# In every second block of the attention layer, a fourth piece is transposed by DMA instead of TensorE

## The chip, the cores and the metric

One Trainium2 chip, one of its cores. The metric is the device time of one execution in microseconds (us), lower being better. The engines are named as in the profile: PE is TensorE (PEld its weight loads), DVE is VectorE, ACT is ScalarE, POOL is GpSimd, SP is SyncE, whose queue (SPq) issues all DMAs of this kernel.

## What is computed

Two graph layers over N = 8192 nodes with D = 256 features. `x` is 8192x256 and `adj` 8192x8192, both float32.

```python
# layer 0 (attention)
scores = x @ H_v                                  # (8192,)
mask   = adj != 0
logits = where(mask, adj * scores[None, :], min)
e      = where(mask, exp(logits - max(logits, axis=1)), 0)
x      = layernorm(x + (e / sum(e, axis=1)) @ x)
# layer 1 (graph convolution)
A      = adj + eye;  d = sum(A, axis=1) ** -0.5
x      = layernorm(x + relu((d[:, None] * A * d[None, :]) @ (x @ W.T)))
```

## The kernel before

`attention_layer` runs first, `convolution_layer` second. Only the first is touched.

The attention layer takes 64 blocks of 128 rows of `adj` (block number `b`). A block is 8192 columns wide, cut in `STEPS` = 8 pieces of `GROUP` = 1024 columns, numbered k = 0 to 7, and in four pairs of pieces. `logits` holds three blocks (`SLOTS`). For each block:

- SP loads the four pairs of `adj` (`load`, 1 MB each).
- ACT sums each pair for the degrees (`sum_adj`, L363).
- POOL multiplies each pair by the scores (`scale`, L327, into the slot of the next block).
- DVE marks the zeros of a pair in PSUM (`mark`, L459), adds the mark and takes the maximum (`mask`, L467).
- ACT takes the exponential of each pair (`exponentiate`, L371).
- Each piece is then transposed, since PE needs the columns on the partitions, and split into two float16 parts, high and low. This is done in one of two ways.
- By PE: eight 128x128 transposes into the one PSUM tensor `turned` (`turn` of PE, L564), ACT copies the high part out (`high_from_psum`, L384, `pe_hi`), DVE subtracts for the low part (`low_from_psum`, L486, `pe_lo`). As `turned` is one tensor, the next piece's transposes wait until DVE has done the low part of the last.
- By DMA: ACT makes the high part before the transpose (`high_row`, L379, `high`), POOL subtracts for the low part (L335, written in place in `logits`), and SP issues two DMA transposes of 128x1024 float16 (`turn` of SP, L278, into `dma_hi` and `dma_lo`, two places each).
- PE multiplies the piece: eight tiles of three matmuls each (L589), summed in `acc`.

Pieces 0, 2, 4, 6, 7 went by PE and 1, 3, 5 by DMA, in every block.

Each engine runs its own program, written out block by block; the order is by step k of the block that PE multiplies, and each kind of work runs a fixed number of steps ahead of it: loads 20, sums 17, scaling 16, marking and masking 15, exponentials and `high_row` 6, POOL's low part 5, SP's transposes 4, PE's transposes 3. So in the order of one block POOL has: low part of piece 5, scale of pair 0, scale of pair 2, low 1, scale 4, low 3, scale 6. ACT has: exp 6, (step 1) `pe_hi` 4 and a sum, exp 0, (step 3) high 1, `pe_hi` 6, a sum, (step 4) `pe_hi` 7, exp 2, (step 5) high 3, `pe_hi` 0, a sum, exp 4, (step 7) high 5, `pe_hi` 2, a sum. DVE has the low part of a PE piece at steps 1, 3, 4, 5, 7, a mark and a mask at each odd step.

Waits that matter below: `scale` waits for the sum of its pair (`adj_summed`) and for the pieces of the slot that it overwrites to have been transposed (`pe_turned`, `dma_turned`). `mask` waits for its `scale` (`scaled`). SP's `turn` waits for the low part and for the piece two DMA places back to have been multiplied (`multiplied`). All waits stand in one queue per engine, so what comes behind waits too.

Of the kernel before, what the change touches and what calls it, by code (L numbers as in the profile page):

```python
# [15 lines left out]
P = 128  # L16
# [50 lines left out]
def attention_layer(nc, x, adj, h_v, scores_row, y_rows, ident):  # L67
# [5 lines left out]
    UNROLL = 6  # L73
    LOAD_AHEAD, SUM_AHEAD, SCALE_AHEAD, MASK_AHEAD = 20, 17, 16, 15
    EXP_AHEAD, HIGH_AHEAD, LOW_AHEAD, DMA_AHEAD, PE_AHEAD, PSUM_LOW_AHEAD = 6, 6, 5, 4, 3, 3
    BY_PE, BY_DMA = [0, 2, 4, 6, 7], [1, 3, 5]
    PE_PLACES, DMA_PLACES = 3, 2
    PAIRS = STEPS // 2
    with ExitStack() as ctx:
# [6 lines left out]
        x_parts = sb("x_parts", [P, NB, 2, D], F16)  # L86
        scores = sb("scores", [P, N], F32)
        logits = sb("logits", [P, SLOTS, N], F32)
        high = sb("high", [P, len(BY_DMA), GROUP], F16)
        dma_hi = sb("dma_hi", [P, DMA_PLACES, GROUP], F16)  # L90
        dma_lo = sb("dma_lo", [P, DMA_PLACES, GROUP], F16)
        pe_hi = sb("pe_hi", [P, PE_PLACES, GROUP], F16)
# [96 lines left out]
        def static_below(r, g, n):  # L189

            return isinstance(r, int) and g < n

        def dma_piece(r, off, k):

            return len(BY_DMA) * number(r, off) + BY_DMA.index(k)

        def pe_piece(r, off, k):

            return len(BY_PE) * number(r, off) + BY_PE.index(k)

        def dma_place(off, k):

            return dma_piece(0, off, k) % DMA_PLACES

        def pe_place(off, k):

            return pe_piece(0, off, k) % PE_PLACES

        def await_place(eng, r, off, k, kinds, places):

            i = kinds.index(k) - places
            back, i = divmod(i, len(kinds))
            if not static_below(r, number(r, off) + back, 0):
                eng.wait_ge(multiplied, STEPS * number(r, off + back) + kinds[i] + 1)
                return True
            return False

        def await_dma_turned(eng, r, off, k):

            rounds = UNROLL * len(BY_DMA) // DMA_PLACES * r + dma_piece(0, off, k) // DMA_PLACES  # L220
            eng.wait_ge(dma_turned[dma_place(off, k)], 32 * (rounds + 1))

        def chunk(off, k, n=1):

# [5 lines left out]

        def high_place(off, k):

            return high[:, BY_DMA.index(k), :]

        block = ctx.enter_context(nc.Block())

        @block.sync
        def _(sp):
            for i in range(SLOTS):
                sp.sem_inc(y_free[i], 16)  # L240

            def load(r, off, c):
                sp.dma_start(logits[:, off % SLOTS, c * LOAD:(c + 1) * LOAD],
                             adj[bass.ds(number(r, off) * P, P), c * LOAD:(c + 1) * LOAD]
                             ).then_inc(loaded[(off % SLOTS) * LOADS + c], 16)

            def prepare():
                sp.dma_start(h_row, h_v.rearrange("d a -> a d").to_broadcast((P, D))
                             ).then_inc(h_in, 16)
                view = x.rearrange("(t p) d -> p t d", p=P)  # L250
                for q in range(QUARTERS):
                    rows = slice(q * QUARTER, (q + 1) * QUARTER)
                    sp.dma_start(x_all[:, rows, :], view[:, rows, :]).then_inc(x_in[q], 16)
                for c in range(LOADS):
                    load(0, 0, c)
                sp.wait_ge(score_rows_ready, 1)
                sp.dma_start(scores_row, score_rows).then_inc(scores_out, 16)
                sp.wait_ge(scores_out, 16)
                flat = scores_row.rearrange("(a t) p -> a (t p)", a=1)
                for c in range(LOADS):  # L260
                    cols = slice(c * LOAD, (c + 1) * LOAD)
                    sp.dma_start(scores[:, cols], flat[:, cols].to_broadcast((P, LOAD))
                                 ).then_inc(scores_in[c], 16)

            def store(r, off):
                sp.wait_ge(y_ready, number(r, off) + 1)
                sp.sem_inc(carried, 1)
                sp.dma_start(y_rows[bass.ds(number(r, off) * P, P), :],
                             y[:, off % SLOTS, :]).then_inc(y_free[off % SLOTS], 16)

            def turn(r, off, k):
                sp.wait_ge(low_ready, dma_piece(r, off, k) + 1)
                sp.sem_inc(carried, 1)
                if await_place(sp, r, off, k, BY_DMA, DMA_PLACES):
                    sp.sem_inc(carried, 1)
                u = dma_place(off, k)
                for to, of in ((dma_hi, high_place(off, k)), (dma_lo, low_place(off, k))):
                    sp.dma_start_transpose(to[:, u, :].rearrange("p (t i) -> p t i", i=P), of  # L278
                                           ).then_inc(dma_turned[u], 16)

            def period(r, off, t):
                if t == -3:
                    prepare()
                for k in range(STEPS):
                    o, there, kk = ahead(off, t, k, DMA_AHEAD)
                    if there and kk in BY_DMA:
                        turn(r, o, kk)
                    if k == 1 and does(t, 0):
                        sp.wait_ge(y_free[off % SLOTS], 16 * uses(r, off))
                        sp.sem_inc(carried, 1)  # L290
                        sp.dma_start(y[:, off % SLOTS, 0:D], x[bass.ds(number(r, off) * P, P), :]
                                     ).then_inc(x_loaded[off % SLOTS], 16)
                    o, there, kk = ahead(off, t, k, LOAD_AHEAD)
                    if there and kk % 2 == 0 and not (t is not None and o == 0):

                        sp.wait_ge(masked, PAIRS * number(r, o - 1) + kk // 2 + 1)
                        sp.sem_inc(carried, 1)
                        load(r, o, kk // 2)
                    if k == 7 and does(t, -1):
                        store(r, off - 1)  # L300

            periods(sp, period)
            for i in range(SLOTS):
                sp.wait_ge(y_free[i], 16 * (1 + len(range(i, NB, SLOTS))))

        @block.gpsimd
        def _(pool):
# [5 lines left out]
            def scale(r, off, t, k):  # L313
# [5 lines left out]
                if t is not None and t < 0:  # L319
                    pool.wait_ge(x_low, 2 * o + k // PAIRS + 1)  # L320
                else:
                    last = max(i for i in BY_PE if i <= k + 1)
                    pool.wait_ge(pe_turned, pe_piece(r, off, last) + 1)
                    if k + 1 in BY_DMA:
                        await_dma_turned(pool, r, off, k + 1)
                pool.wait_ge(adj_summed, PAIRS * number(r, o) + k // 2 + 1)
                pool.tensor_tensor(chunk(o + 1, k, 2), chunk(o, k, 2),  # L327
                                   scores[:, k * GROUP:(k + 2) * GROUP], ALU.mult).then_inc(scaled, 1)
# [1 line left out]
            def period(r, off, t):  # L330
                for k in range(STEPS):
                    o, there, kk = ahead(off, t, k, LOW_AHEAD)
                    if there and kk in BY_DMA:
                        pool.wait_ge(high_ready, dma_piece(r, o, kk) + 1)
                        pool.tensor_tensor(low_place(o, kk), chunk(o, kk), high_place(o, kk),  # L335
                                           ALU.subtract).then_inc(low_ready, 1)
# [6 lines left out]
        def _(act):  # L343
# [28 lines left out]
                               accum_out=pair_exp_sum[:, u, k // 2:k // 2 + 1]).then_inc(exp_done, 1)  # L372

            def high_row(r, off, k):
                if not static_below(r, number(r, off), 1):

                    await_dma_turned(act, r, off - 1, k)
                act.wait_ge(exp_done, PAIRS * number(r, off) + k // 2 + 1)
                act.activation(high_place(off, k), chunk(off, k), ACT.Copy).then_inc(high_ready, 1)  # L379

            def high_from_psum(r, off, k):
                act.wait_ge(pe_turned, pe_piece(r, off, k) + 1)
                await_place(act, r, off, k, BY_PE, PE_PLACES)
                act.activation(pe_hi[:, pe_place(off, k), :], turned[:, :], ACT.Copy).then_inc(hi_ready, 1)  # L384

            def period(r, off, t):
                for k in range(STEPS):
                    if (t, k) in X_PARTS:
                        x_high_part(X_PARTS.index((t, k)))
                    o, there, kk = ahead(off, t, k, HIGH_AHEAD)  # L390
                    if there and kk in BY_DMA:
                        high_row(r, o, kk)
                    o, there, kk = ahead(off, t, k, PE_AHEAD)
                    if there and kk in BY_PE:
                        high_from_psum(r, o, kk)
                    o, there, kk = ahead(off, t, k, SUM_AHEAD)
                    if there and kk % 2 == 0:
# [8 lines left out]
        def _(dve):  # L406
# [120 lines left out]
            def period(r, off, t):  # L527
                for k in range(STEPS):
# [7 lines left out]
                    if low and kl in BY_PE:  # L536
# [10 lines left out]
        def _(pe):  # L547
# [20 lines left out]
            def period(r, off, t):  # L568
# [3 lines left out]
                    pe.wait_ge(slots_free, number(r, off) + 2)  # L572
                for k in range(STEPS):
                    o, there, kk = ahead(off, t, k, PE_AHEAD)
                    if there and kk in BY_PE:
                        turn(r, o, kk)
                    if not does(t, 0):
                        continue
                    if k in BY_PE:
                        pe.wait_ge(lo_ready, pe_piece(r, off, k) + 1)  # L580
                        hi, lo = pe_hi[:, pe_place(off, k), :], pe_lo[:, pe_place(off, k), :]
                    else:
                        await_dma_turned(pe, r, off, k)
# [428 lines left out]
```

## Time and the profile before

| | |
|---|---|
| time, median of 3 runs | 3251.84 us (3251.21 to 3251.91) |
| the profiled execution: its time | 3251.71 us |
| its span, first to last instruction | 3249.9 us |
| granted TensorE clock, mean | 0.996 |
| busy over the span: PE, DVE, ACT, POOL | 95%, 75%, 66%, 50% |
| POOL scaling (L327) | 256 x 4606 ns |
| POOL low parts (L335) | 192 x 2142 ns |
| DVE low parts of PE pieces (L486) | 320 x 1221 ns |
| ACT high parts, row / from PSUM | 192 x 1057 ns / 320 x 1016 ns |

POOL works almost only in the first half of the span, which is the attention layer, so shares of the whole span say little; the stages are read one by one. Busy time counts an engine as busy while an instruction is open; an engine that is never idle need not be the one that sets the pace. "mean ns" of a matmul counts its pipeline too, so that matmuls overlap.

### The profile page before, as it was taken

The page shows a single profiled execution, that of the slowest core. Times are in us where ns is not written, and L with a number is a line of the kernel's source. Part 1 is how long each engine was busy: PE and PEld are TensorE (multiplying, and loading weights), DVE is VectorE, ACT ScalarE, POOL GpSimd, SP SyncE. Part 2 cuts the span into 40 slices and gives each one's busy share as a digit, 9 for nine tenths or more (in the row PEclk, how much of TensorE's full clock was granted, in tenths as well). Part 3 has the DMA queues.
Part 4 walks back from the last instruction along what each step waited for, and adds up shares of the span by engine and source line. Part 5 has one row for each costly group of instructions (what it writes and reads, how often), then busy time and mean ns, then how long its engine had stood idle before and what let it go on. Part 6 is the DMA issues. An engine that isn't in the chain of part 4 may idle for free. (4 is left out here: it accounts for less than half of the span.)

```text
span 3249.9 us, 54796 instructions
## 1 busy us (share of the span) xinstructions
PE 3090.5 (95%) x21252; PEld 2681.6 (83%) x21252; DVE 2452.9 (75%) x3391; ACT 2147.6 (66%) x2225; POOL 1637.9 (50%) x758
## 2 busy tenths in 40 slices
PE   0799999999999999999997999999999999999998
PEld 0688888888888888888886888888888888888887
DVE  7999999999999999999994954454445454555444
ACT  5899899998998999999994544444434344344443
POOL 4999999999999999999992000000000000000000
PEclk9999999999999999999999999999999999999999
DMA  6888898988898989998884855555556555555553
GB/s 234 225 226 232 237 236 232 236 238 231 224 231 237 239 233 225 244 235 224 228 232 122 295 197 199 196 194 190 203 197 207 194 199 202 194 190 202 191 196 122
DMA packets 532573, 696.27 MB, mean 214 GB/s; under 512 B 416689, under 2 KB 466289, under 8 KB 466289
## 3 DMA queue, kind: packets, MB, share of 16 engines
q1 hardware_dynamic: 532336, 692.97, 73.0%
q8 instruction: 167, 2.74, 0.3%
q14 instruction: 70, 0.57, 0.1%
HBM read 575.28 MB, written 16.94 MB: 182 GB/s over the span
## 5 line engine op out<-in xcount | busy, mean ns | idle before, releaser
L327 POOL TENSOR_TENSOR logits<-logits,scores 128x2048 f32<-128x2048 f32 x256 | 1178.9, 4606 | 127.0 <-ACT logits L363 127.0
L874 DVE TENSOR_TENSOR edges_lo<-edges,edges_hi 128x1024 fp32r<-128x1024 f32 x512 | 627.9, 1226 | 688.9 <-ACT edges_hi L797 687.8
L797 ACT ACTIVATE edges_hi<-edges 128x1024 fp32r<-128x1024 f32 x512 | 543.0, 1061 | 850.6 <-PE a_acc L980 829.0
L589 PE MATMUL acc<-x_parts,pe_hi 128*128 128x256 f16 x5120 | 852.9, 273 | 0.0
L974 PE MATMUL a_acc<-edges_hi,support 128*128 128x512 f32 x2048 | 800.9, 391 | 18.9 <-DVE support L866 18.9
L980 PE MATMUL a_acc<-edges_hi,support 128*128 128x512 f32 x2048 | 797.7, 390 | 0.0
L977 PE MATMUL a_acc<-edges_lo,support 128*128 128x512 f32 x2048 | 797.7, 390 | 0.0
L589 PE MATMUL acc<-x_parts,pe_lo 128*128 128x256 f16 x2560 | 698.1, 273 | 0.0
L766 POOL MEMSET passed<- 128x1 f16 x240 | 25.1, 105 | 1291.6 <-DMA edges<-in_adj_turned 1291.6
L459 DVE TENSOR_SCALAR absent<-logits 128x2048 f32<-128x2048 f32 x256 | 585.8, 2288 | 0.8 <-issue 0.2
L467 DVE CUSTOM_DVE_ANT_0 logits<-logits,absent 128x2048 f32<-128x2048 f32 x256 | 584.6, 2283 | 0.5 <-issue 0.3
L589 PEld LDWEIGHTS acc<-x_parts,pe_hi 128*128 128x128 f16 x5120 | 501.2, 98 | 56.8
L371 ACT ACTIVATE logits<-logits,exp_bias 128x2048 f32<-128x2048 f32 x256 | 510.3, 1993 | 10.3 <-DVE exp_bias L480 10.3
L589 PE MATMUL acc<-x_parts,dma_hi 128*128 128x256 f16 x3072 | 513.5, 273 | 0.0
L363 ACT ACTIVATE logits<-logits 128x2048 f32<-128x2048 f32 x256 | 487.0, 1902 | 11.1 <-DMA logits<-in_adj 11.1
L974 PEld LDWEIGHTS a_acc<-edges_hi,support 128*128 128x128 f32 x2048 | 385.2, 188 | 99.1 <-DVE support L866 19.2
L980 PEld LDWEIGHTS a_acc<-edges_hi,support 128*128 128x128 f32 x2048 | 385.0, 188 | 80.2
L977 PEld LDWEIGHTS a_acc<-edges_lo,support 128*128 128x128 f32 x2048 | 385.1, 188 | 79.9
L335 POOL TENSOR_TENSOR logits<-logits,high 128x1024 f16<-128x1024 f32 x192 | 411.3, 2142 | 37.2 <-ACT high L379 37.2
L384 ACT ACTIVATE pe_hi<-turned 128x1024 f16<-128x1024 f32 x320 | 325.2, 1016 | 157.8 <-PE turned L564 153.6
L486 DVE TENSOR_TENSOR pe_lo<-turned,pe_hi 128x1024 f16<-128x1024 f32 x320 | 390.6, 1221 | 48.5 <-ACT pe_hi L384 37.1
L564 PE MATMUL turned<-ident,logits 128*128 128x128 f32 x2560 | 337.1, 275 | 92.4 <-ACT logits L371 51.2
(80 smaller groups left out, 2373.7 us busy)
## 6 DMA issues: line engine op xcount, KB each, us to landing
logits<-in_adj SPq DMA_DIRECT2D x256, 1024.0 KB, 5.6
edges<-in_adj_turned SPq DMA_DIRECT2D x256, 1024.0 KB, 4.8
y_rows<-y SPq DMA_DIRECT2D x64, 130.0 KB, 3.1
y_in<-y_rows SPq DMA_DIRECT2D x16, 520.0 KB, 4.2
x_again<-y_rows SPq DMA_DIRECT2D x16, 520.0 KB, 5.8
logits<-in_x SPq DMA_DIRECT2D x4, 2048.0 KB, 17.1
y<-in_x SPq DMA_DIRECT2D x64, 128.0 KB, 2.6
out<-y SPq DMA_DIRECT2D x16, 512.0 KB, 3.0
```

The costliest lines, as they stand in the source:

```text
L327: pool.tensor_tensor(chunk(o + 1, k, 2), chunk(o, k, 2), scores[:, k * GROUP:(k + 2) * GROUP], ALU.mult).then_inc(scaled, 1)
L335: pool.tensor_tensor(low_place(o, kk), chunk(o, kk), high_place(o, kk), ALU.subtract).then_inc(low_ready, 1)
L363: act.activation(chunk(off, k, 2), chunk(off, k, 2), ACT.Identity, accum_out=pair_adj_sum[:, u, k // 2:k // 2 + 1]).then_inc(adj_summed, 1)
L371: act.activation(chunk(off, k, 2), chunk(off, k, 2), ACT.Exp, bias=exp_bias[:, u:u + 1], accum_out=pair_exp_sum[:, u, k // 2:k // 2 + 1]). ...
L459: dve.tensor_scalar(absent[:, :], chunk(off, k, 2), 0.0, MASKED, ALU.is_equal, ALU.mult).then_inc(marked, 1)
L467: dve.tensor_tensor_reduce(chunk(off, k, 2), chunk(off + 1, k, 2), absent[:, :], 1.0, 2 * MASKED, ALU.add, ALU.max, pair_max[:, u, k // 2: ...
L589: mm = pe.matmul(acc[off % 2][:, 0:D], weights[:, tile], x_parts[:, j, part, :], start=(j == 0 and weights is hi and part == 0), stop=(j = ...
L797: act.activation(high[:, k % RING, :], edges[:, c % PLACES, k % 2 * GROUP:(k % 2 + 1) * GROUP], ACT.Copy).then_inc(hi_ready, 1)
L874: dve.tensor_tensor(low[:, k % RING, :], edges[:, k // 2 % PLACES, k % 2 * GROUP:(k % 2 + 1) * GROUP], high[:, k % RING, :].bitcast(F32), ...
L974: pe.matmul(acc[t % 2][h][:, :], support[:, j, 0, half], high[:, k % RING, cols], start=(j == 0), stop=False, skip_group_check=True)
L977: pe.matmul(acc[t % 2][h][:, :], support[:, j, 0, half], low[:, k % RING, cols], start=False, stop=False, skip_group_check=True)
L980: mm = pe.matmul(acc[t % 2][h][:, :], support[:, j, 1, half], high[:, k % RING, cols], start=False, stop=(j == NB - 1), skip_group_check=True)
```

## The change

The even blocks stay as they were. In the odd blocks piece 7 goes by DMA too, so that they have pieces 1, 3, 5, 7 by DMA and 0, 2, 4, 6 by PE. Since the number of pieces of a kind now differs from block to block, the places and semaphore values are taken from two lists over all blocks (`DMA_ORDER`, `PE_ORDER`). `high` keeps three places, now used in turn, so `high_row` waits for the DMA piece three back in the list.

```diff
-    BY_PE, BY_DMA = [0, 2, 4, 6, 7], [1, 3, 5]
+    HIGH_PLACES = 3
+    BY_DMA = [[1, 3, 5], [1, 3, 5, 7]]
+    BY_PE = [[k for k in range(STEPS) if k not in kinds] for kinds in BY_DMA]
+    DMA_ORDER = [(b, k) for b in range(NB) for k in BY_DMA[b % 2]]
+    PE_ORDER = [(b, k) for b in range(NB) for k in BY_PE[b % 2]]
+    DMA_NUMBER = {at: i for i, at in enumerate(DMA_ORDER)}
+    PE_NUMBER = {at: i for i, at in enumerate(PE_ORDER)}
...
         def dma_piece(r, off, k):
 
-            return len(BY_DMA) * number(r, off) + BY_DMA.index(k)
+            return DMA_NUMBER[off, k]
...
+        def await_multiplied(eng, order, i):
+
+            if i < 0:
+                return False
+            b, k = order[i]
+            eng.wait_ge(multiplied, STEPS * b + k + 1)
+            return True
+
+        def await_dma_turned(eng, i):
+
+            eng.wait_ge(dma_turned[i % DMA_PLACES], 32 * (i // DMA_PLACES + 1))
...
         def high_place(off, k):
 
-            return high[:, BY_DMA.index(k), :]
+            return high[:, DMA_NUMBER[off, k] % HIGH_PLACES, :]
...
-                if await_place(sp, r, off, k, BY_DMA, DMA_PLACES):
+                if await_multiplied(sp, DMA_ORDER, dma_piece(r, off, k) - DMA_PLACES):
...
-                    last = max(i for i in BY_PE if i <= k + 1)
+                    last = max(i for i in BY_PE[off % 2] if i <= k + 1)
                     pool.wait_ge(pe_turned, pe_piece(r, off, last) + 1)
-                    if k + 1 in BY_DMA:
-                        await_dma_turned(pool, r, off, k + 1)
+                    if by_dma(off, k + 1):
+                        await_dma_turned(pool, dma_piece(r, off, k + 1))
...
             def high_row(r, off, k):
-                if not static_below(r, number(r, off), 1):
-
-                    await_dma_turned(act, r, off - 1, k)
+                if dma_piece(r, off, k) >= HIGH_PLACES:
+
+                    await_dma_turned(act, dma_piece(r, off, k) - HIGH_PLACES)
```

What moves in the engines' programs is seen at block 1, the first odd one. On POOL, `logits<-logits,high` is a low part and `logits<-logits,scores` a scale. Before, the two scales of pairs 0 and 2 stand together:

```order
20 L335 TENSOR_TENSOR logits<-logits,high 128x1024
21 L327 TENSOR_TENSOR logits<-logits,scores 128x2048 x2
22 L335 TENSOR_TENSOR logits<-logits,high 128x1024
23 L327 TENSOR_TENSOR logits<-logits,scores 128x2048
24 L335 TENSOR_TENSOR logits<-logits,high 128x1024
25 L327 TENSOR_TENSOR logits<-logits,scores 128x2048
```

In the changed kernel the same stretch has one low part more:

```order
20 L347 TENSOR_TENSOR logits<-logits,high 128x1024
21 L339 TENSOR_TENSOR logits<-logits,scores 128x2048
22 L347 TENSOR_TENSOR logits<-logits,high 128x1024
23 L339 TENSOR_TENSOR logits<-logits,scores 128x2048
24 L347 TENSOR_TENSOR logits<-logits,high 128x1024
25 L339 TENSOR_TENSOR logits<-logits,scores 128x2048
26 L347 TENSOR_TENSOR logits<-logits,high 128x1024
27 L339 TENSOR_TENSOR logits<-logits,scores 128x2048
```

The low part of piece 7 now stands between the scale of pair 0 and that of pair 2, and everything that POOL does later stands behind it.

On ACT, `high` is a `high_row`, `pe_hi` a `high_from_psum`, `pair_adj_sum` a sum and `pair_exp_sum` an exponential. Before, from the exp 6 of the block on:

```order
39 L371 ACTIVATE logits,pair_exp_sum<-logits,exp_bias 128x2048
40 L384 ACTIVATE pe_hi<-turned 128x1024
41 L363 ACTIVATE logits,pair_adj_sum<-logits 128x2048
42 L371 ACTIVATE logits,pair_exp_sum<-logits,exp_bias 128x2048
43 L379 ACTIVATE high<-logits 128x1024
44 L384 ACTIVATE pe_hi<-turned 128x1024
45 L363 ACTIVATE logits,pair_adj_sum<-logits 128x2048
46 L384 ACTIVATE pe_hi<-turned 128x1024
47 L371 ACTIVATE logits,pair_exp_sum<-logits,exp_bias 128x2048
48 L379 ACTIVATE high<-logits 128x1024
```

And in the changed kernel:

```order
39 L383 ACTIVATE logits,pair_exp_sum<-logits,exp_bias 128x2048
40 L391 ACTIVATE high<-logits 128x1024
41 L396 ACTIVATE pe_hi<-turned 128x1024
42 L375 ACTIVATE logits,pair_adj_sum<-logits 128x2048
43 L383 ACTIVATE logits,pair_exp_sum<-logits,exp_bias 128x2048
44 L391 ACTIVATE high<-logits 128x1024
45 L396 ACTIVATE pe_hi<-turned 128x1024
46 L375 ACTIVATE logits,pair_adj_sum<-logits 128x2048
47 L383 ACTIVATE logits,pair_exp_sum<-logits,exp_bias 128x2048
48 L391 ACTIVATE high<-logits 128x1024
```

A `high` (piece 7) has come in after exp 6, and the second of the two `pe_hi` around the sum, that of piece 7 ahead of exp 2, has gone.

On SP, the stretch from the transposes of piece 5 on was this (`DMA logits<-in_adj` is a load of `adj`):

```order
24 L278 DMA_TRANSPOSE dma_lo<-logits 128x8x128
25 L291 DMA y<-in_x 128x256
26 L243 DMA logits<-in_adj 128x2048 x2
27 L278 DMA_TRANSPOSE dma_hi<-high 128x8x128
28 L278 DMA_TRANSPOSE dma_lo<-logits 128x8x128
29 L243 DMA logits<-in_adj 128x2048
```

and is now this:

```order
24 L290 DMA_TRANSPOSE dma_lo<-logits 128x8x128
25 L303 DMA y<-in_x 128x256
26 L255 DMA logits<-in_adj 128x2048
27 L290 DMA_TRANSPOSE dma_hi<-high 128x8x128
28 L290 DMA_TRANSPOSE dma_lo<-logits 128x8x128
29 L255 DMA logits<-in_adj 128x2048
30 L290 DMA_TRANSPOSE dma_hi<-high 128x8x128
31 L290 DMA_TRANSPOSE dma_lo<-logits 128x8x128
32 L255 DMA logits<-in_adj 128x2048
```

The two transposes of piece 7, with their waits, stand between two loads that were issued together. On PE the eight transposes of piece 7 and on DVE its low part are gone from the odd blocks.

## Rows read from the trace of the kernel before

**Rows 1.** Windows: stretch, its length, busy us of each engine, clock, DMA share, GB/s.

```profile
1014.00:1040.04 26.04, 25.55 (x234) 23.04 (x233) 25.59 (x37) 23.56 (x25) 24.50 (x8) 1.00 0.82 235
```

**Rows 2.** Waits from 400 to 1600 us (46 blocks): total us, times, longest.

```profile
POOL logits L327 <- ACT logits L363: 60.3, 93, 1.0
...
POOL logits L335 <- ACT high L379: 11.7, 46, 0.5
PE turned L564 <- DVE pe_lo L486: 22.1, 46, 0.8
```

**Rows 3.** Timeline of POOL, block 35 and the next: start, duration, [idle before].

```profile
1018.18 4.57 POOL L327 TENSOR_TENSOR logits<-logits,scores 128x2048 f32<-128x2048 f32 x1
1023.30 4.57 POOL L327 TENSOR_TENSOR logits<-logits,scores 128x2048 f32<-128x2048 f32 x1 [0.55 <-ACT logits L363]
1027.82 2.14 POOL L335 TENSOR_TENSOR logits<-logits,high 128x1024 f16<-128x1024 f32 x1
1029.91 4.56 POOL L327 TENSOR_TENSOR logits<-logits,scores 128x2048 f32<-128x2048 f32 x1
1034.74 2.13 POOL L335 TENSOR_TENSOR logits<-logits,high 128x1024 f16<-128x1024 f32 x1 [0.26 <-ACT high L379]
1037.60 4.56 POOL L327 TENSOR_TENSOR logits<-logits,scores 128x2048 f32<-128x2048 f32 x1 [0.73 <-ACT logits L363]
...
1044.21 4.55 POOL L327 TENSOR_TENSOR logits<-logits,scores 128x2048 f32<-128x2048 f32 x1
```

**Rows 4.** Timeline of DVE, the same stretch.

```profile
1021.61 1.21 DVE L486 TENSOR_TENSOR pe_lo<-turned,pe_hi 128x1024 f16<-128x1024 f32 x1
1022.92 2.29 DVE L467 CUSTOM_DVE_ANT_0 logits<-logits,absent 128x2048 f32<-128x2048 f32 x1
...
1031.56 1.23 DVE L486 TENSOR_TENSOR pe_lo<-turned,pe_hi 128x1024 f16<-128x1024 f32 x1
...
1035.60 1.22 DVE L486 TENSOR_TENSOR pe_lo<-turned,pe_hi 128x1024 f16<-128x1024 f32 x1 [0.17 <-ACT pe_hi L384]
...
1048.94 2.29 DVE L467 CUSTOM_DVE_ANT_0 logits<-logits,absent 128x2048 f32<-128x2048 f32 x1
```

**Rows 5.** Timeline of ACT, the same stretch.

```profile
1020.22 1.02 ACT L384 ACTIVATE pe_hi<-turned 128x1024 f16<-128x1024 f32 x1 [0.88 <-PE turned L564]
...
1030.51 1.02 ACT L384 ACTIVATE pe_hi<-turned 128x1024 f16<-128x1024 f32 x1 [1.26 <-PE turned L564]
...
1033.60 1.06 ACT L379 ACTIVATE high<-logits 128x1024 f16<-128x1024 f32 x1
1034.57 1.01 ACT L384 ACTIVATE pe_hi<-turned 128x1024 f16<-128x1024 f32 x1
1035.47 1.90 ACT L363 ACTIVATE logits<-logits 128x2048 f32<-128x2048 f32 x1
```

**Rows 6.** Timeline of PE: two transposes of the first blocks, one of block 35.

```profile
100.54 1.94 PE L564 MATMUL turned<-ident,logits 128*128 128x128 f32 x8 [8.79 <-DVE pe_lo L486]
...
118.06 1.06 PE L564 MATMUL turned<-ident,logits 128*128 128x128 f32 x8 [1.98 <-DVE pe_lo L486]
...
1029.41 1.06 PE L564 MATMUL turned<-ident,logits 128*128 128x128 f32 x8 [0.49 <-DVE pe_lo L486]
```

**Rows 7.** Timeline of SP's queue, block 35: issues, their start and length.

```profile
1022.90 1.25 SPq L278 DMA_TRANSPOSE dma_hi<-high  x1
...
1026.25 0.84 SPq L243 DMA_DIRECT2D logits<-in_adj  x2
```

**Rows 8.** The DMA transposes into dma_hi from 400 to 1600 us: issue to landing.

```profile
DMA to landing us min/median/max: 3.0/4.7/7.6
```

**Rows 9.** Windows of block 35: DMA idle, in transposes, in loads.

```profile
1019.20:1023.80 4.60, 4.60 (x44) 4.21 (x43) 4.54 (x7) 3.72 (x6) 4.05 (x2) 1.00 0.02 7
1024.00:1027.00 3.00, 3.00 (x29) 2.77 (x28) 3.00 (x6) 2.84 (x4) 3.00 (x1) 1.00 0.96 186
1029.00:1032.00 3.00, 2.59 (x24) 2.44 (x25) 2.91 (x5) 1.74 (x4) 3.00 (x2) 1.00 1.02 418
```

More of the change, by code:

```diff
@@ L88, in attention_layer @@
         logits = sb("logits", [P, SLOTS, N], F32)
-        high = sb("high", [P, len(BY_DMA), GROUP], F16)
+        high = sb("high", [P, HIGH_PLACES, GROUP], F16)
         dma_hi = sb("dma_hi", [P, DMA_PLACES, GROUP], F16)
@@ L191, in static_below, with by_dma, by_pe @@
             return isinstance(r, int) and g < n
+        def by_dma(off, k):
+            return (off, k) in DMA_NUMBER
+        def by_pe(off, k):
+            return (off, k) in PE_NUMBER
         def dma_piece(r, off, k):
-            return len(BY_DMA) * number(r, off) + BY_DMA.index(k)
+            return DMA_NUMBER[off, k]
         def pe_piece(r, off, k):
-            return len(BY_PE) * number(r, off) + BY_PE.index(k)
+            return PE_NUMBER[off, k]
         def dma_place(off, k):
-            return dma_piece(0, off, k) % DMA_PLACES
+            return DMA_NUMBER[off, k] % DMA_PLACES
         def pe_place(off, k):
[L207 to L221, printed above, removed]
+            return PE_NUMBER[off, k] % PE_PLACES
+        def await_multiplied(eng, order, i):
[6 more added lines that the diff above has]
+            eng.wait_ge(dma_turned[i % DMA_PLACES], 32 * (i // DMA_PLACES + 1))
         def chunk(off, k, n=1):
@@ L285, in period @@
                     o, there, kk = ahead(off, t, k, DMA_AHEAD)
-                    if there and kk in BY_DMA:
+                    if there and by_dma(o, kk):
                         turn(r, o, kk)
@@ L332, in period @@
                     o, there, kk = ahead(off, t, k, LOW_AHEAD)
-                    if there and kk in BY_DMA:
+                    if there and by_dma(o, kk):
                         pool.wait_ge(high_ready, dma_piece(r, o, kk) + 1)
@@ L382, in high_from_psum @@
                 act.wait_ge(pe_turned, pe_piece(r, off, k) + 1)
-                await_place(act, r, off, k, BY_PE, PE_PLACES)
+                await_multiplied(act, PE_ORDER, pe_piece(r, off, k) - PE_PLACES)
                 act.activation(pe_hi[:, pe_place(off, k), :], turned[:, :], ACT.Copy).then_inc(hi_ready, 1)
@@ L390, in period @@
                     o, there, kk = ahead(off, t, k, HIGH_AHEAD)
-                    if there and kk in BY_DMA:
+                    if there and by_dma(o, kk):
                         high_row(r, o, kk)
                     o, there, kk = ahead(off, t, k, PE_AHEAD)
-                    if there and kk in BY_PE:
+                    if there and by_pe(o, kk):
                         high_from_psum(r, o, kk)
@@ L535, in period @@
                     oo, low, kl = ahead(off, t, k, PSUM_LOW_AHEAD)
-                    if low and kl in BY_PE:
+                    if low and by_pe(oo, kl):
                         low_from_psum(r, oo, kl)
@@ L574, in period @@
                     o, there, kk = ahead(off, t, k, PE_AHEAD)
-                    if there and kk in BY_PE:
+                    if there and by_pe(o, kk):
                         turn(r, o, kk)
@@ L578, in period @@
                         continue
-                    if k in BY_PE:
+                    if by_pe(off, k):
                         pe.wait_ge(lo_ready, pe_piece(r, off, k) + 1)
@@ L582, in period @@
                     else:
-                        await_dma_turned(pe, r, off, k)
+                        await_dma_turned(pe, dma_piece(r, off, k))
                         hi, lo = dma_hi[:, dma_place(off, k), :], dma_lo[:, dma_place(off, k), :]
```

## The prediction

> **What bounds the kernel now.** I read the windows first, then the waits, then the timelines of one block, engine by engine. The attention layer repeats itself: POOL's scale of pair 0 starts at 1018.18 in block 35 and at 1044.21 in the next [rows 3], DVE's mask of pair 0 at 1022.92 and 1048.94 [rows 4]. The period is 26.04 us. In such a period PE is busy 25.55, DVE 25.59, POOL 24.50 and ACT 23.56 us [rows 1]. Four engines near the period mean that no busy share names the bound; the waits do.
>
> They are few and periodic [rows 2]. PE waits once a block for DVE's low part, 22.1/46 = 0.48 us. POOL waits 60.3/46 = 1.31 us for ACT's sums and 11.7/46 = 0.25 us for ACT's high part, 1.56 us in all. Nobody is shown waiting for POOL. That is misleading. The scale of pair 0 ends at 1018.18 + 4.57 = 1022.75 [rows 3], and the mask that needs it starts at 1022.92; DVE's work ahead of it ended at 1021.61 + 1.21 = 1022.82 [rows 4]. In the next block the scale ends at 1048.76 and the mask starts at 1048.94. So the mask of pair 0 starts 0.17 us after POOL, each time: POOL has no slack there.
>
> The loop that closes in 26.04 us is this. From the mask at 1022.92 DVE goes on to the low part of piece 6, PE's transposes of piece 7 wait for it (1029.41, [rows 6]), ACT waits 1.26 us for these (1030.51), then does `pe_hi` 7, exp 2, high 3 (1033.60), `pe_hi` 0 (1034.57) and the sum (1035.47, [rows 5]); POOL waits 0.73 us for that sum and starts scale 6 at 1037.60, then low 5, then scale 0 from 1044.21 to 1048.76 [rows 3], and the mask starts at 1048.94. Its length is 1048.94 - 1022.92 = 26.02 us. POOL's part of it has no gap: scale, low, scale. The part from the mask to scale 6 is 1037.60 - 1022.92 = 14.68 us.
>
> **The change part by part.** It acts in 32 odd blocks.
>
> Removed on DVE: one low part of 1.22 us [rows 4]. Removed on PE: eight transposes, 1.06 us with the pipeline's end [rows 6], some 0.9 us of PE's time. Moved on ACT: `pe_hi` 7 (1.02) goes, and so does the wait of 1.26 us ahead of it; a high of 1.06 us comes in after exp 6, where ACT waits 0.88 us for PE now [rows 5]. So `pe_hi` 4 is at most 1.06 - 0.88 = 0.2 us late, and it ends at 1021.24 + 0.2 = 1021.44, ahead of its low part at 1021.61 [rows 4]: nothing. From step 4 on ACT's sums come about 2 us earlier in an odd block. All of this shortens the DVE, PE and ACT part of the loop, in odd blocks alone.
>
> Added on POOL: one low part between scale 0 and scale 2. From start to start a low part takes 1029.91 - 1027.82 = 2.09 us and a scale 1027.82 - 1023.30 = 4.52 us [rows 3]. Without waits, POOL's odd block would go, from scale 0 at 1018.18: low 7 at 1022.70, scale 2 at 1024.79, low 1 at 1029.31, scale 4 at 1031.40, low 3 at 1035.92, scale 6 at 1038.01. Its inputs are there: high 7 by 1020.5, the sums all earlier than they are now. Scale 6 starts at 1037.60 now, so **POOL is 1038.01 - 1037.60 = 0.41 us late**. Put the other way, the 2.09 us fill the 1.56 us of waits (0.60 + 0.31 + 0.77 = 1.68 us when taken from start to start) and leave 0.4 us. Low 5 and scale 0 follow without a gap, so the mask of pair 0 of the next, even block is 0.41 us late, and from there the loop runs its 14.68 us as before, since an even block is unchanged: 26.04 us. A pair of blocks takes 52.08 + 0.41 = 52.49 us.
>
> What DVE and PE save does not help: in the odd block they wait for POOL at mask 2, 4 and 6, and the 1.4 us by which PE is ahead (0.9 and its wait of 0.48) are waited out at the transposes of piece 7 in the even block, where the wait should grow from 0.49 to about 0.49 + 1.4 + 0.4 = 2.3 us.
>
> DMA: SP can issue piece 7's transposes only when PE has multiplied piece 3, about 1029.0, as it issued piece 5's at 1022.90 after piece 1 [rows 7]. A landing takes 4.7 us, at most 7.6 [rows 8], so it is there by 1035 to 1037; POOL's scale 6 needs it at 1038.0. Queued behind are the second load of the two issued at 1026.25, which now leaves about 1031.6, then pieces 1 and 3 and two more loads, each 3 to 4 us later than now. The transposes move 186 GB/s and the loads 418 [rows 9]. The two of a piece, 2 x 128 x 1024 x 2 bytes = 0.52 MB, then take 2.8 us. The DMA engines stand idle for 4.6 us of a block, share 0.02 [rows 9], which holds that even were it half as long again, and the even block, with its own 4.6 us, drains what is left. I price DMA at nothing. Without that cover it costs what is late: one us in a pair is 30 us in all.
>
> The Trainium skill (Advanced Engine Details and Errata, X-Bar Transpose (TRN2)) says that transpose DMAs are as fast as regular ones. The row does not bear that out here, with 186 against 418 GB/s. By the skill's rule the pair would take 1.3 us and be hidden as well, so the sum would be the same and only the DMA rival's chance smaller; I go by the row.
>
> **The sum.** The delay counts where a later block still has a mask 0 to start: odd blocks 1 to 59, 30 of them. 30 x 0.41 = +12.3 us. At the end no scales are left and PE sets the pace, so what PE saved counts: its lead from block 61, 1.4 us, and the transposes of block 63, 0.9 us: -2.3 us. Together +10.0 us. On the profiled execution's own 3251.71 us that gives 3261.7 us; the median of the runs is 0.13 us above that execution, which is less than the last digit is worth, so 3261.7 stands.
>
> **The rivals.** What can be told from no change is about 0.2%, 6.5 us.
>
> A. *Half hidden.* POOL's lateness shrinks because something I take for fixed gives way, such as the 0.17 us from scale to mask, or low parts that run a little shorter. At 0.1 to 0.25 us a pair it is +0.6 to +5 us, about 3254 us. Against: the 0.41 us is a difference of rows that repeat each block. Chance 0.15.
>
> B. *Faster.* If POOL never waited in even blocks either, a pair would cost it 52.08 - 2 x 1.68 + 2.09 = 50.81 us, 1.27 less: 30 x 1.27 + 2.3 = 40 us, 3211 us. DVE and PE would allow it, as both lose over 0.9 us in a pair. It needs the even block's chain from mask 0 to the sum before scale 6 to run over 0.41 us shorter than its 14.68; from that point the sign turns. For it speaks that four engines lose work or waits; against it that every link of that chain is an instruction of an unchanged block. Chance 0.08.
>
> C. *DMA late.* More transposes make loads or pieces land after POOL or ACT want them. For: SP's queue is strict, the loads leave up to 4 us later, landings reach 7.6 us [rows 8]. Against: the idle 4.6 us, and no engine waits for a DMA now. If one landing a pair is 1 us too late: +30 us on the forecast, 3291 us. Chance 0.09.
>
> D. *The clock.* PE's wait of 2.3 us may drop its clock. After an idle time of 8.79 us eight transposes took 1.94 us, after 1.98 us they took 1.06 [rows 6], so the wait is longer than one shown to be harmless. At the lower level (1.2 GHz) those transposes cost 0.9 us more on the loop, and the matmuls behind them could add 2: 30 x 0.9 to 30 x 3 us, 3288 to 3350. Chance 0.05. The Trainium skill (TensorE: Matmul & The Clock Gate, HAM oscillation) warns of kernels in which a wait that comes back in each tile drops the clock each time; taken for this wait, that rule gives this rival's times.
>
> **How the numbers follow.** The forecast has 0.63, with its own range 3258 to 3265 us (0.3 to 0.45 us a pair, the end's gain 1 to 3 us). Slower by over 0.2% is the forecast, C and D, 0.63 + 0.09 + 0.05, less a little that falls short of 6.5 us: 0.76. Within 0.2% is A and that little: 0.16. Faster is B: 0.08. The range for 8 in 10 goes from 3252, which takes in most of A and leaves B out, to 3274, which takes in a small C and leaves out the rest of C and D.
>
> **What the changed profile would show.** POOL without a gap from scale 0 to scale 6 of odd blocks; a pair of 52.5 us; POOL's waits for sums only in even blocks; DVE held up before mask 0 and in odd blocks before masks 4 and 6; PE's wait for DVE only in even blocks, about 2.3 us; no wait for a DMA. The prediction is wrong if a pair takes under 52.1 us, if POOL waits in odd blocks, or if someone waits for a landing or PE's clock falls.

## The result and the profile after

The changed kernel takes 3280.59 us (median of 4 runs, 3279.98 to 3281.18), the kernel before 3251.88 us (4 runs). The ratio is 1.0089, 95% interval 1.0071 to 1.0106: **slower by 28.7 us**. The forecast was 3261.7 us, in a range of 3252 to 3274.

The waits of the changed kernel from 400 to 1600 us (who waited for whom: us in total, times, longest), against [rows 2]:

```profile
ACT pe_hi L396 <- PE turned L576: 104.0, 58, 4.1
...
PE turned L576 <- DVE pe_lo L498: 48.2, 22, 2.5
DVE carrier L478 <- POOL logits L339: 43.2, 92, 0.8
POOL logits L339 <- ACT logits L375: 27.1, 22, 1.9
POOL logits L347 <- ACT high L391: 22.8, 22, 1.7
DVE pe_lo L498 <- ACT pe_hi L396: 22.7, 44, 1.3
ACT logits L375 <- DMA logits<-in_adj: 2.1, 4, 0.8
```

Much is as forecast. DVE now waits for POOL, 92 times, four in each pair of blocks. POOL waits for sums 22 times in place of 93, and for ACT's high part 22 times in place of 46, in even blocks only. PE waits for DVE once in a pair, not once in a block, and 2.2 us each in place of 0.48. Four short waits for a load of `adj` are new, 2.1 us in all.

POOL's timeline from scale 0 of block 33 (start, duration, [idle before]) shows the odd block without a gap, as [rows 3] does not, and then, in even block 34, the low part of piece 3 and scale 6 with waits of 1.43 and 1.29 us:

```profile
982.44 4.55 POOL L339 TENSOR_TENSOR logits<-logits,scores 128x2048 f32<-128x2048 f32 x1
986.96 2.13 POOL L347 TENSOR_TENSOR logits<-logits,high 128x1024 f16<-128x1024 f32 x1
989.06 4.54 POOL L339 TENSOR_TENSOR logits<-logits,scores 128x2048 f32<-128x2048 f32 x1
...
1002.27 4.54 POOL L339 TENSOR_TENSOR logits<-logits,scores 128x2048 f32<-128x2048 f32 x1
...
1025.98 2.13 POOL L347 TENSOR_TENSOR logits<-logits,high 128x1024 f16<-128x1024 f32 x1 [1.43 <-ACT high L391]
1029.41 4.57 POOL L339 TENSOR_TENSOR logits<-logits,scores 128x2048 f32<-128x2048 f32 x1 [1.29 <-ACT logits L375]
...
1036.03 4.57 POOL L339 TENSOR_TENSOR logits<-logits,scores 128x2048 f32<-128x2048 f32 x1
```

Scale 6 of the odd block starts 1002.27 - 982.44 = 19.83 us after its scale 0; before it was 1037.60 - 1018.18 = 19.42 [rows 3]. That is the 0.41 us.

But this pair takes 1036.03 - 982.44 = 53.59 us, not 52.49. Two pairs in a row, as windows (stretch, length, busy us of PE, PEld, DVE, ACT, POOL, granted clock, DMA share, GB/s), show that pairs come in two lengths, and what goes with the length:

```profile
1036.03:1089.64 53.61, 51.62 (x459) 46.15 (x457) 49.99 (x72) 47.59 (x49) 50.87 (x16) 0.97 0.97 230
1089.64:1142.12 52.48, 50.53 (x464) 45.80 (x462) 50.20 (x72) 47.57 (x49) 50.88 (x16) 1.00 0.97 244
```

The short pair is the forecast, 52.48 us, at full clock. The long one has a stretch at the lower clock. Of the 30 pairs from scale 0 of block 1 on, 13 take 52.45 to 52.50 us and 17 take 53.54 to 53.89 us; each of the 17 holds one stretch at the lower level, and none of the 13 does. PE's timeline around the transposes of piece 7 in blocks 32 and 34, and the window behind the second:

```profile
967.62 1.06 PE L576 MATMUL turned<-ident,logits 128*128 128x128 f32 x8 [1.95 <-DVE pe_lo L498]
971.15 1.07 PE L576 MATMUL turned<-ident,logits 128*128 128x128 f32 x8
...
1020.09 1.62 PE L576 MATMUL turned<-ident,logits 128*128 128x128 f32 x8 [2.46 <-DVE pe_lo L498]
1025.28 1.04 PE L576 MATMUL turned<-ident,logits 128*128 128x128 f32 x8
```

```profile
1020.50:1023.00 2.50, 2.50 (x14) 2.01 (x13) 1.86 (x3) 1.25 (x2) 2.50 (x1) 0.50 0.98 378
```

After the wait of 2.46 us the granted clock is 0.50, that is 1.2 of 2.4 GHz. The eight transposes take 1.62 in place of 1.06 us, and the next eight, of piece 0, start 5.19 us behind them in place of 3.53. PE loses 1.66 us, of which 1.11 reach the pair. So the loss is about 30 x 0.43 us (52.48 against the 52.05 of a typical pair before) and 17 x 1.11 us, 12.9 + 18.9 = 31.8 us. In the two traces the 30 pairs differ by 31.0 us, since four pairs of the kernel before are up to 0.35 us longer than the typical one, and what follows them, from scale 0 of block 61 on, is 1.6 us shorter in the changed kernel (1552.9 us in place of 1554.5). That it was the clock, and not something that came with it, had to be shown.

### The profile page after: what moved, and what is told of

Its sections match the earlier page's. It is cut to its first block and busy times, and to the rows that moved or that the text cites. A ratio compares the mean times of both kernels' runs of the same rounds, so it can differ in the third digit from the quotient of the medians.

```text
span 3279.3 us, 54380 instructions
## 1 busy us (share of the span) xinstructions
PE 3084.3 (94%) x20996; PEld 2673.8 (82%) x20996; DVE 2416.5 (74%) x3359; ACT 2157.1 (66%) x2225; POOL 1701.6 (52%) x790
## 5 line engine op out<-in xcount | busy, mean ns | idle before, releaser
L601 PE MATMUL acc<-x_parts,pe_hi 128*128 128x256 f16 x4608 | 794.1, 278 | 0.0
L601 PE MATMUL acc<-x_parts,pe_lo 128*128 128x256 f16 x2304 | 639.7, 278 | 0.0
L601 PE MATMUL acc<-x_parts,dma_hi 128*128 128x256 f16 x3584 | 599.0, 273 | 0.0
L601 PEld LDWEIGHTS acc<-x_parts,pe_hi 128*128 128x128 f16 x4608 | 460.2, 100 | 60.5
L347 POOL TENSOR_TENSOR logits<-logits,high 128x1024 f16<-128x1024 f32 x224 | 480.2, 2144 | 53.4 <-ACT high L391 53.4
L601 PE MATMUL acc<-x_parts,dma_lo 128*128 128x256 f16 x1792 | 488.5, 273 | 0.0
L576 PE MATMUL turned<-ident,logits 128*128 128x128 f32 x2304 | 306.1, 277 | 127.3 <-DVE pe_lo L498 76.1
L396 ACT ACTIVATE pe_hi<-turned 128x1024 f16<-128x1024 f32 x288 | 294.1, 1021 | 168.8 <-PE turned L576 159.3
```

The source lines that it names most:

```text
L601: mm = pe.matmul(acc[off % 2][:, 0:D], weights[:, tile], x_parts[:, j, part, :], start=(j == 0 and weights is hi and part == 0), stop=(j = ...
```

## The experiments

Each change is shown against the changed kernel, or the one before where the text says so. Each ratio is against runs of the kernel before that were made beside it: 3252.45 us (18 and 6 matmuls, POOL's low part, light transposes), 3252.13 (2 matmuls, DVE's low part, low part of piece 6), 3251.84 and 3251.28 us (both low parts, on the changed kernel and on the one before).

**Matmuls in PE's wait.** In PE's program, ahead of the transposes of piece 7 in even blocks, with FILL at 18, 6 or 2:

```diff
                     if there and by_pe(o, kk):
+                        if kk == 7 and does(t, 0):
+                            for _ in range(FILL):
+                                pe.matmul(acc[off % 2][:, D:2 * D], x_parts[:, 0, 0, 0:P],
+                                          x_parts[:, 1, 0, :], start=False, stop=False,
+                                          skip_group_check=True)
                         turn(r, o, kk)
```

> The changed kernel with 18 idle matmuls of 256 columns on TensorE in each even block, ahead of the transposes of piece 7, where TensorE waited 2.46 us for VectorE; they write a part of the accumulator's bank that nobody reads. Theory: that wait drops TensorE's clock in 16 of 30 pairs of blocks at 1.11 us each, and the rest of the loss is GpSimd's 0.41 us a pair. Then the 18 matmuls (about 2.0 us) leave a wait of some 0.5 us, no stretch at the lower clock, every pair at 52.48 us, and a time of 3280.6 - 16 x 1.11 = 3262.8 us, range 3260 to 3265. Rival, the DMA queue: the long pairs are long because more transposes are queued and the clock only follows; then the time stays at 3281, or rises with the work added. Rival, the order of waits in the changed kernel: stays at 3281 too.

> As the kernel with 18 idle matmuls, with 6 of them (about 0.65 us), which leave a wait of about 1.8 us. Waits of 1.98 us in the kernel before and 1.67 and 1.95 us in the changed one went without a drop. Theory: none or few of the 16 drops are left, 3263 to 3266 us. If the drops depend only little on the length of this wait, most of them stay, 3275 to 3281 us. Rival, the DMA queue: 3281 us.

> As the kernel with 6 idle matmuls, with 2, which leave a wait of about 2.2 us, between 1.8 us (no drop) and 2.46 us (16 drops in 30 pairs). If length decides, there are fewer drops than 16, perhaps none; at 1.11 us each the time is 3263 to 3281 us.

With 18: 3263.81 us (3263.25 to 3264.81), ratio 1.0036 (1.0022 to 1.0049). With 6: 3264.41 us, ratio 1.0035 (1.0021 to 1.0048). With 2, a single run: 3276.77 us. The waits from 400 to 1600 us with 18 and with 6, one fence each:

```profile
PE turned L577 <- DVE pe_lo L499: 11.5, 23, 0.5
```

```profile
PE turned L577 <- DVE pe_lo L499: 41.8, 23, 1.8
```

Work was added and 17 us were saved. With 18 no stretch at the lower clock is left in the layer and all pairs but one (52.78) take about 52.5 us. With 6 the waits of 1.78 to 1.85 us cost nothing; one long pair is left, at the end of the layer, after a wait of 2.10 us. With 2 the wait is 2.21 to 2.28 us after an undisturbed pair, and 11 of these 19 waits were followed by a fall of the clock, as was one of 2.03 us: 12 pairs are long. In the changed kernel itself (30 waits read from PE's timeline) all 13 waits of 2.45 us and over were followed by a fall, 4 of the 16 of 1.93 to 1.99 us, and not the one of 2.26 us.

So within this series longer waits drop the clock more often. Length alone does not decide it: in other kernels below, 2.04 to 2.06 us were followed by a fall 25 times in 29, and 2.25 us 19 times in 30. In the changed kernel the waits alternate between 2.46 and 1.95 us because a long pair costs PE half a microsecond of its lead (1.66 - 1.11 us), so that it waits less the next time.

**POOL's added low part alone.** On the kernel before, all pieces as they were, with `EXTRA` at 1:

```diff
+                if k == 2 and t > 0 and t % 2 == 1:
+                    pool.wait_ge(pe_turned, pe_piece(r, off, 4) + 1)
+                    pool.tensor_tensor(chunk(off, 4).bitcast(F16)[:, 0:EXTRA * GROUP],
+                                       scores[:, 0:EXTRA * GROUP],
+                                       x_parts[:, 0:2 * EXTRA, :, :].rearrange("p a b d -> p (a b d)"),
+                                       ALU.subtract).then_inc(spared, 1)
...
```

> The kernel before, with one more subtraction of 128x1024 on GpSimd between the scales of pairs 0 and 2 in odd blocks 1 to 61 (its result is overwritten and not used); pieces, transposes and DMAs as before. Theory: GpSimd's added low part alone makes a pair 52.08 + 0.4 = 52.5 us, 30 times, so 3251.9 + 12.3 = 3264 us, without a drop of the clock, since TensorE's wait grows only from 0.49 to 0.9 us. Rival, GpSimd has slack: no change, 3252 us. Rival, the loss comes with the DMA transposes or the new waits: no change either.

3263.35 us (3262.53 to 3263.84), ratio 1.0033 (1.0021 to 1.0045), forecast 3264. Every second block is longer and a pair takes 52.46 us. POOL's waits for sums fell from [rows 2]'s 60.3 us to 24.6, and DVE waits for POOL:

```profile
PE turned L574 <- DVE pe_lo L496: 27.2, 46, 0.7
POOL logits L337 <- ACT logits L373: 24.6, 46, 0.7
DVE carrier L476 <- POOL logits L337: 13.6, 45, 0.4
```

One subtraction whose result nobody uses explains the loss that is not the clock's, and POOL, for which next to nobody was shown waiting, had no slack.

About 1 us of the 10.9 comes from a fall of the clock all the same (scale 0 of block 1 starts at 133.83 in place of 132.88 us). It stands at 118 us, after a wait of 1.98 us, the very wait that [rows 6] shows without one; the eight transposes take 1.57 in place of 1.06 us:

```profile
117.89 1.57 PE L574 MATMUL turned<-ident,logits 128*128 128x128 f32 x8 [1.98 <-DVE pe_lo L496]
```

**Piece 7's transposes made light.**

```diff
                 for to, of in ((dma_hi, high_place(off, k)), (dma_lo, low_place(off, k))):
+                    if k == 7:
+                        sp.dma_start(to[:, u, 0:64], of[:, 0:64]).then_inc(dma_turned[u], 16)
+                        continue
```

> The changed kernel with the two DMA transposes of piece 7 in odd blocks replaced by two small plain copies of 64 columns, on the same semaphores. It leaves out the transposition of piece 7 there, so those columns of the product are not the reference's. Theory: DMA is not what is late, so the time stays within 2 us of 3280.6, with the same 16 or so drops of the clock. Rival, the DMA queue: the long pairs go and the time falls to 3262 or below.

3281.23 us (3279.39 to 3282.94), 0.6 us from the changed kernel, with 16 long pairs. The DMA share from 400 to 1600 us fell from 0.95 to 0.88, changed kernel first:

```profile
400.00:1600.00 1200.00, 1151.78 (x10313) 1037.73 (x10312) 1130.14 (x1602) 1072.39 (x1086) 1150.02 (x340) 0.98 0.95 238
```

```profile
400.00:1600.00 1200.00, 1152.19 (x10317) 1038.39 (x10315) 1130.51 (x1607) 1072.84 (x1086) 1149.92 (x340) 0.98 0.88 228
```

Together with the kernels above, which give both parts of the loss without touching a DMA, that puts the DMA rival out. (SP's order and its waits are the same in this kernel; only the transfers are small.)

**The low part of piece 7 on DVE.** In odd blocks, at step 2, DVE does what POOL did, and POOL's next low part, of piece 1, waits for it:

```diff
-                    if there and by_dma(o, kk):
+                    if there and by_dma(o, kk) and kk != 7:
+                        if kk == 1 and by_dma(o - 1, 7):
+                            pool.wait_ge(low_ready, dma_piece(r, o, kk))
...
+                    if k == 2 and does(t, 0) and by_dma(off, 7):
+                        dve.wait_ge(high_ready, dma_piece(r, off, 7) + 1)
+                        dve.wait_ge(low_ready, dma_piece(r, off, 7))
+                        dve.tensor_tensor(low_place(off, 7), chunk(off, 7), high_place(off, 7),
+                                          ALU.subtract).then_inc(low_ready, 1)
```

> The changed kernel with the low part of piece 7 in odd blocks made by VectorE (two SBUF inputs) instead of GpSimd, at step 2. GpSimd then has the work of before, VectorE too, TensorE 0.9 us a pair less. Theory: the 0.41 us a pair goes, TensorE's wait in even blocks is about 1.9 us and drops no clock, so a pair takes 51.7 to 52.08 us and the kernel 3238 to 3250 us. Rival: VectorE and GpSimd get in each other's way when both read two SBUF operands; the low part or a scale then stretches by up to some 2.5 us in odd blocks, 3260 to 3320 us.

3327.16 us, ratio 1.0231 (1.0216 to 1.0247): the rival's mechanism, and a time above its range. The DVE timeline has one such operation in a pair, and it takes over three times the 1.22 us of [rows 4]. Two of them, with the scale of POOL that runs beside the first, and the last one of the layer, when no scale runs any more:

```profile
1010.37 4.56 POOL L339 TENSOR_TENSOR logits<-logits,scores 128x2048 f32<-128x2048 f32 x1 [0.73 <-ACT logits L377]
...
1012.15 3.86 DVE L549 TENSOR_TENSOR logits<-logits,high 128x1024 f16<-128x1024 f32 x1
...
1067.10 4.18 DVE L549 TENSOR_TENSOR logits<-logits,high 128x1024 f16<-128x1024 f32 x1
...
1825.92 1.22 DVE L549 TENSOR_TENSOR logits<-logits,high 128x1024 f16<-128x1024 f32 x1
```

The low parts of [rows 4] have the same form but read PSUM and SBUF; this one reads SBUF twice. Beside a scale it ends at 1016.01, 1.08 us after the scale (1014.93), and so do all 31 that meet one; alone it takes 1.22 us. The Trainium skill (SBUF — State Buffer, SBUF: two separate sides) says that such an operation and one of GpSimd that reads SBUF lock each other out for a whole instruction; the rows agree. POOL then waits 1.16 us for it ahead of its next low part, in each pair. Pairs at full clock take 54.15 us, against 52.48, and 16 stretches at the lower clock are left.

**The even half of the loop.** The forecast's loop runs in even blocks from the mask of pair 0 over the mark of pair 2 to the low part of piece 6. First only that low part was moved ahead of the mark, on the changed kernel and on the one before:

```diff
+                    low_first = k == 3 and does(t, 0) and off % 2 == 0
+                    if low_first:
+                        low_from_psum(r, oo, kl)
                     if there and kk % 2 == 0:
                         mark(r, o, kk)
...
```

> The changed kernel, with VectorE's low part of piece 6 moved ahead of the mark of pair 2 in even blocks. The loop's even half runs from the mask of pair 0 over that mark (2.3 us) to this low part, so it becomes some 2.3 us shorter. Theory (the loop through GpSimd sets the pace and the change could not help because the even half was left as it was): with the even half no longer binding, GpSimd's own work is next, 50.81 us a pair, or VectorE's, about 50.6; a pair comes to 50.9 to 51.6 us, 0.5 to 1.2 less than before, so 3215 to 3238 us, with TensorE's wait in even blocks short and few or no drops of the clock. Rival, the loop is not what binds (the engines' sum of work and waits is): within 5 us of 3281.

> The kernel before with the same move of the low part of piece 6 ahead of the mark of pair 2 in even blocks. There ScalarE gives its high part only at 1027.35 while VectorE is free at 1025.46, so VectorE would wait 1.9 us; VectorE has 0.35 us a block to spare. Theory: this move alone makes the kernel before slower, by 1 to 1.6 us a pair, 3280 to 3300 us; it pays only with the changed kernel, in which TensorE comes 1.4 us earlier in even blocks. Rival, the move is good by itself: 3235 to 3250 us.

3287.42 us, ratio 1.0108 (1.0093 to 1.0124), and 3328.22 us, ratio 1.0234 (1.022 to 1.0248). The first is a miss of theory and rival alike; the second is slower, as expected, but beyond its range. PE's timeline of the first shows why: the wait for DVE had moved on from the transposes of piece 7 (0.77 us in this pair, none in the others from 400 to 1600 us) to those of piece 0 (2.25 us in every pair), which wait for the low part of piece 7, still behind the mask.

```profile
1021.75 1.06 PE L579 MATMUL turned<-ident,logits 128*128 128x128 f32 x8 [0.77 <-DVE pe_lo L498]
1027.68 1.39 PE L579 MATMUL turned<-ident,logits 128*128 128x128 f32 x8 [2.25 <-DVE pe_lo L498]
```

The clock fell after 19 of the 30 waits of 2.25 us, and after 23 of them in the kernel before with this move. Pairs at full clock take 52.74 us in the first and 53.82 us in the second.

So both low parts were moved: low 6, mark 2, low 7, mask 2, in even blocks; then also with the loads of adj one step earlier.

```diff
+                    moved = does(t, 0) and off % 2 == 0
+                    if moved and k == 3:
+                        low_from_psum(r, off, 6)
                     if there and kk % 2 == 0:
                         mark(r, o, kk)
                     tail_part(r, off, t, k, 0)
+                    if moved and k == 3:
+                        low_from_psum(r, off, 7)
...
```

> The changed kernel; in even blocks VectorE's step 3 goes: low part of piece 6, mark of pair 2, low part of piece 7, mask of pair 2. In the kernel that moved piece 6 alone, the wait had only moved on: TensorE waited 2.25 us for the low part of piece 7, which stood behind the mask. Theory: with both early the even half of the loop is some 2.3 us shorter, TensorE waits little there and its clock holds; GpSimd's work sets the pace, 50.9 to 51.6 us a pair, 3215 to 3238 us. But in that kernel ScalarE also waited 1.17 and 0.74 us for loads of adj; if loads bind now, a pair takes 51.6 to 52.5 us, 3238 to 3262 us. Rival, the even half is not what binds: 3280 us or more.

> The same, with each load of adj issued one step earlier (21 steps ahead in place of 20), ahead of the transposes of that step in SP's queue, as soon as the mask before it allows. Theory: the waits for loads go and the pair comes to 50.9 to 51.6 us, 3215 to 3238 us, faster than the kernel before by 0.4 to 1.1%. Rival: SP now waits for masks ahead of its transposes, so pieces turned by DMA come late; then someone waits for a landing of dma_hi or dma_lo and the gain is gone, 3240 us or more.

**3208.39 us** (3208.19 to 3209.62), ratio 0.9867 (0.9851 to 0.9884), faster than both kernels, and than the range expected. A pair takes 50.80 us, the 50.81 us that the forecast gave as POOL's own work, and no stretch at the lower clock is left in the layer. With the earlier loads it is 3211.68 us, ratio 0.9877 (0.986 to 0.9893): no better, and the pieces by DMA now come late at times (ACT waits for a landing of `dma_lo` 7 times, 6.0 us, where it did not before). Windows and waits of the first, 400 to 1600 us:

```profile
400.00:1600.00 1200.00, 1187.05 (x10768) 1069.07 (x10766) 1170.24 (x1675) 1116.98 (x1134) 1199.42 (x355) 1.00 1.01 250
```

```profile
DVE carrier L478 <- POOL logits L339: 27.5, 49, 0.8
...
PE turned L581 <- DVE pe_lo L498: 12.2, 25, 0.6
...
POOL logits L339 <- DMA dma_lo<-logits: 0.6, 1, 0.6
```

POOL is busy 1199.42 of 1200 us.

Last, the same order on the kernel before, in even blocks and in all:

> The kernel before (all blocks with five pieces by TensorE) with VectorE's new order of step 3 in even blocks: low 6, mark 2, low 7, mask 2. It tells whether the 3208 us come of the order alone. Theory: without the fourth DMA piece in odd blocks TensorE has no lead of 1.4 us in even ones, ScalarE's high part of piece 6 comes about 1.9 us after VectorE is free, and VectorE, with 25.69 us of work in 26.04, cannot make that up: 0.7 to 1.5 us a pair slower, 3270 to 3300 us. Rival, the order alone is the gain and the fourth DMA piece adds nothing: 3205 to 3235 us; with both partly, 3235 to 3250 us.

> The same with the new order in every block. Theory: VectorE waits for ScalarE's high part of piece 6 in every block, 3280 to 3350 us. Rival: TensorE and ScalarE settle into another rhythm, in which the high part of piece 6 is in time, and a block is bounded by VectorE's 25.7 us: 3225 to 3240 us.

In even blocks 3325.48 us, ratio 1.0227 (1.021 to 1.0244), worse than expected. The few pairs at full clock take 53.18 us, 1.13 us more than before, within the 0.7 to 1.5 us expected, and DVE waits for ACT's high part as expected; the kernel before first, then this one:

```profile
DVE pe_lo L486 <- ACT pe_hi L384: 8.0, 46, 0.2
```

```profile
DVE pe_lo L486 <- ACT pe_hi L384: 81.4, 77, 2.3
```

What was not expected is the clock: it falls in 24 of the 30 pairs, after waits of PE of 2.04 to 2.06 us, and these pairs take 54.8 us. 30 x 1.13 + 24 x 1.63 = 73 us, nearly all of the 74.2.

In all blocks 3220.79 us, ratio 0.9906 (0.9889 to 0.9922), 4 us below the rival's range: here the rival held and my theory fell. DVE waits for ACT's high part only 12.9 us. The window of the latter kernel:

```profile
400.00:1600.00 1200.00, 1198.59 (x10884) 1081.37 (x10882) 1185.00 (x1691) 1105.46 (x1127) 1146.34 (x329) 1.00 0.90 237
```

The order alone, in all blocks, brings a pair to 51.17 us, and PE, not DVE, is the bound: it is busy 1198.59 of 1200 us and waits for nobody. There the fourth DMA piece should have its worth: it takes 0.9 us from PE, and the pair falls to POOL's 50.80. The ratios 0.9906 and 0.9867 lie some 12 us apart, and their intervals just miss each other. But the two kernels differ in the order of the odd blocks too, and the changed kernel with the new order in all blocks was not run, so that these 12 us are the piece's is argued and not shown.

## Why the prediction was wrong

- **The loop and POOL's term: right.** 0.41 us a pair was forecast; pairs at full clock take 52.48 against 52.05 us. The subtraction alone gave +10.9 us, where this term said +12.3, and the kernel with 18 matmuls +11.4 us, where the whole sum said +10.0.
- **DMA at nothing: right in the time.** Making piece 7's transposes light changed nothing. The profile was to show no wait for a DMA, and ACT waited for a load 4 times from 400 to 1600 us, 2.1 us in all.
- **PE's wait: right in place, nearly in size.** About 2.3 us in even blocks was forecast; it was 2.46 us after a short pair and 1.95 after a long one.
- **The step that failed is that this wait costs nothing.** The text saw that it was "longer than one shown to be harmless", the 1.98 us of [rows 6], and still gave the clock a chance of 0.05 and no term in the sum. Waits of 2.45 us and over dropped the clock each time, some of 1.95 us too, and 17 falls at 1.11 us are 18.9 us, as much as the whole miss. Nor was the 1.98 us proof of harmlessness: the same wait was followed by a fall in the kernel with POOL's subtraction. The rival D had the place and the mechanism, with a price of 0.9 us or more for every pair; in fact the falls came in 17 of 30. That each one shortens the next wait is part of why; falls also left out pairs where the wait stayed at 2.25 us. The Trainium skill's warning (TensorE: Matmul & The Clock Gate, HAM oscillation), cited there, is borne out in part: the trace shows the clock fall at a wait that comes back in each pair, in 17 pairs of 30 and not each time.
- **The end of the layer: somewhat smaller.** 2.3 us were to come back; from scale 0 of block 61 on the changed kernel is 1.6 us shorter.
- **Rival B, faster,** did not occur in the change alone, but its number, 50.81 us a pair, was met to 0.01 us once the even half of the loop was shortened.

One thing stays open: what decides, beside its length, whether a wait drops the clock. Waits of 1.95 us did it 4 times in 16 in the changed kernel, waits of 2.04 to 2.06 us 25 times in 29 with the new order in even blocks of the kernel before.

## What to carry to other kernels

Where several engines are nearly full, follow the loop of waits through the rows: an engine for which nobody is shown waiting can still be in it, if its results are used 0.17 us after they are there. When work is taken from TensorE, ask where its new lead is waited out, in one piece or in many: a wait of some 2 us that comes back in every round needs a price, even where the trace shows one like it at full clock, and idle matmuls in it are cheap insurance if they are enough (6 and 18 were here, 2 were not). A change that loses may be waiting for another one; cut the binding loop first and then judge it again.

## What the runs showed of the hardware

Adding 18 matmuls, about 2 us of PE work a pair, made the kernel 17 us faster (3263.8 against 3280.6 us). After the same wait of TensorE, 1.98 us, the clock stayed in one kernel and fell in another. A subtraction of 128x1024 on DVE with two SBUF operands took 3.8 to 4.2 us where a scale of GpSimd was running, ending 1.08 us after it each time, and 1.22 us where none was. In the fastest kernel the DMA share reads 1.01 from 400 to 1600 us, and the waits for landings were still under 5 us in these 1200.
